# Difference planes stored one element further, second-block stores a body sooner, and input in 512 KB transfers

### What does this kernel compute?

```python
def _L0_conv_ref(x, filters, w1, b1):
    ...
    xr = x.reshape(Bb * C, 1, Hh, Ww)
    kern = filters.reshape(SO * 2, 1, K, K)
    feat = jax.lax.conv_general_dilated(xr, kern, window_strides=(1, 1), padding=[(pad, pad), (pad, pad)],
                                        dimension_numbers=('NCHW', 'OIHW', 'NCHW'))
    feat = feat.reshape(Bb, C, SO, 2, Hh, Ww)
    mag = jnp.sqrt(feat[:, :, :, 0] ** 2 + feat[:, :, :, 1] ** 2)
    mag = jnp.swapaxes(mag, -1, -2)
    mag = mag.reshape(Bb, C * SO, Hh, Ww)
    y = jnp.einsum('oc,bchw->bohw', w1, mag) + b1[None, :, None, None]
    ...

x = x + _L0_conv_ref(_gn(x), ...)
x = x + _L1_conv_ref(_gn(x), ...)
x = x + _L2_conv_ref(_gn(x), ...)
x = x + _L3_conv_ref(_gn(x), ...)
```

### What does the change do?

The first kind of difference planes is stored at column 4 of its rows, not 3; the difference pass and the direct pass read that kind one column further (4 or 8, and 4). A load is 2184 elements (4368 bytes) a run, not 2180. For image 0, the stores of the fourth and fifth chunk of channels take bodies 4 to 8, not 4 to 9; the stores of the second block and of the seam rows are issued with bodies 9 to 14, not 10 to 15. The input of images 1 to 3 comes in 12 transfers of 512 KB, one for each of bodies 16 to 27, not in 24 of 256 KB, two for each.

```diff
@@ -57,7 +57,7 @@
 NG = B * NQ
 CQ = C // 2
 HROWS = QR // 2
-LOAD = QRUN + 4
+LOAD = QRUN + 8
 LW_BODY = 25
 TWIDE = QRUN + 80
 YH = HR // 2
@@ -431,9 +431,9 @@
                 bottom = 4 - r if block == 1 and yh == 1 else 0
                 buf, row = (HL, kind * AREA + ZROWS + a - top) if block == 0 else (HL1, kind * AREA1)
                 rows = top + r1 - r0 + bottom
-                early = 3 if top and kind == 1 else 0
-                n = early + rows * ROW + (8 if bottom else 0)
-                first = LEAD + (YH * yh + r0 + 3 + r - top) * ROW + (3 if kind == 1 else 0) - early
+                early = 4 if top and kind == 1 else 0
+                n = early + rows * ROW + (12 if bottom else 0)
+                first = LEAD + (YH * yh + r0 + 3 + r - top) * ROW + (4 if kind == 1 else 0) - early
                 if kind == 0:
                     to = bass.AP(planes_x, (b * C + c0) * XPL * PLANE + r * COPIES * PLANE + first,
                                  [[XPL * PLANE, c1 - c0], [PLANE - 1, COPIES], [1, n]])
@@ -499,8 +499,8 @@
 
             def later_input(n):
 
-                sp.dma_start(X[:, NPIX + n * CHUNK:NPIX + (n + 1) * CHUNK],
-                             xt[:, NPIX + n * CHUNK:NPIX + (n + 1) * CHUNK]).then_inc(xt_in[n // NCH], 16)
+                sp.dma_start(X[:, NPIX + n * (2 * CHUNK):NPIX + (n + 1) * (2 * CHUNK)],
+                             xt[:, NPIX + n * (2 * CHUNK):NPIX + (n + 1) * (2 * CHUNK)]).then_inc(xt_in[n // (NCH // 2)], 16)
 
             sp.wait_ge(zeros_set, 2)
             for i in range(6):
@@ -523,17 +523,19 @@
                 if 2 <= n < 4:
                     for i in range(3 * (n - 2), 3 * (n - 1)):
                         chunk_out(2, i)
-                elif 4 <= n < 10:
+                elif 4 <= n < 7:
                     for i in range(2):
-                        chunk_out(3 + (n - 4) // 3, (n - 4) % 3 * 2 + i)
-                elif 10 <= n < 16:
-                    if n % 2 == 0:
-                        sp.wait_ge(staged, staged_by(0, 1, (n - 10) // 2))
-                    half_planes(n - 10, 1, 0)
-                    seam(n - 10, 0, SEAM, half_out[3])
-                elif n < 28:
-                    later_input(2 * (n - 16))
-                    later_input(2 * (n - 16) + 1)
+                        chunk_out(3, (n - 4) * 2 + i)
+                elif 7 <= n < 9:
+                    for i in range(3):
+                        chunk_out(4, (n - 7) * 3 + i)
+                elif 9 <= n < 15:
+                    if n % 2 == 1:
+                        sp.wait_ge(staged, staged_by(0, 1, (n - 9) // 2))
+                    half_planes(n - 9, 1, 0)
+                    seam(n - 9, 0, SEAM, half_out[3])
+                elif 16 <= n < 28:
+                    later_input(n - 16)
                 if n in REST:
                     seam(REST.index(n), SEAM, BLOCK[0][1], half_out[1])
                 if n == CQ + 8:
@@ -1147,7 +1149,7 @@
                             x_sums(i * 4 + (2 * par - 3))
 
                         for b in range(1, B):
-                            ve.wait_ge(xt_in[b - 1], 16 * NCH)
+                            ve.wait_ge(xt_in[b - 1], 16 * NCH // 2)
                             advance_pairs(g, 2 * b - 1, 2 * b + 1, two_sums)
                         ve.wait_ge(x_stat, (B - 1) * NCH)
                         aggregate(mv, B - 1, bstx)
@@ -1560,7 +1562,7 @@
                                 for img in range(2):
                                     last = nc.tensor.matmul(
                                         quadrant(bank, half, img), fwx[64 * t:64 * t + 64, buf, wt, 2 * kt + ri, :],
-                                        window(buf, img, t, half, h, 4 * kt + (0 if t else 3)),
+                                        window(buf, img, t, half, h, 4 * kt + (0 if t else 4)),
                                         start=False, stop=kt == wt == 1,
                                         skip_group_check=True)
                 if kts[-1] == 1:
@@ -1576,7 +1578,7 @@
                             for img in range(2):
                                 last = nc.tensor.matmul(
                                     quadrant(c_bank[ri], half, 1 - img), fwx[64 * t:64 * t + 64, buf, wt, 12 + ri, :],
-                                    window(buf, img, t, half, h, 3), start=False, stop=turn == wt == 1)
+                                    window(buf, img, t, half, h, 3 if t else 4), start=False, stop=turn == wt == 1)
                 last.then_inc(conv_done, 1)
 
             def mix(par, joint):
```

### Where does the old version spend its time?

The page is one execution under the profiler, slowest core; times in us unless marked ns, Lnnn a source line. Parts: engine busy times, 40 slices in busy tenths (PEclk is TensorE's granted clock), DMA queues, the critical chain, the costliest instruction groups (busy, mean ns, idle before and its releaser), DMA issues.

```text
span 2493.9 us, 180885 instructions
## 1 busy us (share of the span) xinstructions
PE 2343.2 (94%) x80492; PEld 1555.1 (62%) x80492; DVE 1847.5 (74%) x3315; ACT 1629.6 (65%) x2941; POOL 285.1 (11%) x199
## 2 busy tenths in 40 slices
PE   4999899999999999999999999999999988999765
PEld 2556566666666667666666676666566656675455
DVE  6658787877777777677777767676798778867658
ACT  3667677777777777777777777777777752212340
POOL 0100021111000000010000000000132002223112
PEclk9999999999999999999999999999999989999888
DMA  6889989987888888778888888987777750100213
GB/s 205 246 260 298 259 272 304 306 271 218 246 256 259 268 260 264 220 220 248 258 262 268 264 250 234 254 239 219 210 211 211 217 183 4 60 4 2 77 44 137
DMA packets 164743, 529.41 MB, mean 212 GB/s; under 512 B 40400, under 2 KB 41228, under 8 KB 163728
## 3 DMA queue, kind: packets, MB, share of 16 engines
q1 hardware_dynamic: 164400, 527.68, 71.0%
q0 software_dynamic: 224, 0.06, 0.0%
HBM read 459.79 MB, written 67.78 MB: 212 GB/s over the span
## 4 chain that ended last, share of the span: by engine, by line
PE 85%; DVE 7%; DMA 3%; issue 2%; SPq 2%; ACT 1%; DVEq 0%; ACTq 0%
PE pc L1561 26%; PE pc L1546 17%; PE py L1590 9%; PE pn L1577 8%; PE pw L1577 5%; PE pc L1673 4%; PE pw L1548 4%; PE pn L1548 4%; PE pc L1689 3%; PE py L1673 2%; DMA patch<-planes_d 2%; SPq L484 1%; DMA X<-xt 1%; DVE R L1449 1%; DVE mhl L1085 1%
## 5 line engine op out<-in xcount | busy, mean ns | idle before, releaser
L1561 PE MATMUL pc<-patch,fwx 64*32 64x512 f16 x24576 | 854.9, 380 | 17.7 <-DMA patch<-planes_d 11.7
L1079 DVE TENSOR_TENSOR sqr<-sqr,sqi 128x512 f32<-128x512 f32 x768 | 486.2, 688 | 434.5 <-ACT sqi L800 420.0
L1546 PE MATMUL pc<-patch,fwx 64*32 64x512 f16 x12288 | 724.5, 378 | 5.6 <-DMA patch<-planes_x 5.5
L1087 DVE TENSOR_TENSOR mhl<-mag,mhl 128x512 f16<-128x512 f32 x768 | 621.7, 810 | 26.3
L1561 PEld LDWEIGHTS pc<-patch,fwx 64*32 64x32 f16 x24576 | 452.4, 92 | 254.7 <-issue 36.6
L1546 PEld LDWEIGHTS pc<-patch,fwx 64*32 64x32 f16 x12288 | 400.1, 92 | 216.8 <-issue 52.5
L808 ACT ACTIVATE mag<-sqr 128x512 f32<-128x512 f32 x768 | 458.3, 631 | 17.5 <-DVE sqr L1079 17.4
L1577 PE MATMUL pn<-patch,fwx 64*32 64x512 f16 x6144 | 437.0, 383 | 0.9 <-issue 0.9
L1577 PE MATMUL pw<-patch,fwx 64*32 64x512 f16 x6144 | 437.0, 383 | 0.0
L1548 PE MATMUL pn<-patch,fwx 64*32 64x512 f16 x6144 | 387.8, 379 | 0.0
L1548 PE MATMUL pw<-patch,fwx 64*32 64x512 f16 x6144 | 386.4, 377 | 0.0
(11 more groups left out here) (220 smaller groups left out, 2254.7 us busy)
## 6 DMA issues: line engine op xcount, KB each, us to landing
patch<-planes_x SPq DMA_DIRECT2D x1024, 136.2 KB, 4.2
patch<-planes_d SPq DMA_DIRECT2D x1024, 136.2 KB, 2.7
patch<-planes_d SPq DMA_DIRECT2D x256, 545.0 KB, 5.5
planes_d<-HL SPq DMA_DIRECT2D x12, 714.0 KB, 6.9
out<-X SPq DMA_DIRECT2D x32, 256.0 KB, 2.8
X<-xt SPq DMA_DIRECT2D x24, 256.0 KB, 6.2
planes_d<-HL SPq DMA_DIRECT2D x16, 374.0 KB, 6.2
planes_x<-HL SPq DMA_DIRECT2D x6, 714.0 KB, 7.3
```

What stands on the lines that cost most here:

```text
L1079: nc.vector.tensor_tensor(sqr[:, p, :], sqr[:, p, :], sqi[:, p, :], ALU.add).then_inc(power_done, 1)
L1087: ins = nc.vector.tensor_tensor(mhl[:, par, 1, ORDER[i], :], mag[:, ORDER[i], :], mhl[:, par, 0, ORDER[i], :], ALU.subtract)
L1546: nc.tensor.matmul(quadrant(re_bank[ri], half, img), fwx[rows, buf, wt, 4 + 2 * kt + ri, :], moving, start=first, stop=kt == wt == 1)
L1561: last = nc.tensor.matmul(quadrant(bank, half, img), fwx[64 * t:64 * t + 64, buf, wt, 2 * kt + ri, :], window(buf, img, t, half, h, 4 * kt ...
```

### How long did it take before?

| what | value |
|---|---|
| median of 3 runs | 2493.43 us (2490.78 to 2499.3) |
| the profiled execution: its own time, its span | 2495.82 us, 2493.9 us |
| TensorE matmul, busy | 2343.2 us, 94% of the span |
| VectorE, ScalarE, GpSimd, busy | 1847.5, 1629.6, 285.1 us |
| moved by DMA | 529.41 MB, 164743 packets, 71.0% of 16 engines' span on the main queue |
| the chain of work that ended last | PE 85%, DVE 7%, DMA 3%, issue 2% |
| difference pass (L1561), matmuls and busy | 24576, 854.9 us |
| direct pass (L1577, `pn` and `pw`), matmuls | 6144 each, mean 383 ns of one |
| loads from `planes_d`: 1024 of 136.2 KB, 256 of 545.0 KB | 2.7 and 5.5 us from issue to landing |
| loads from `planes_x`: 1024 of 136.2 KB | 4.2 us |

### Did it help?

New time over old: 0.9935, so faster.

The changed kernel takes 2483.28 us (median of 14 runs, 2475.54 to 2495.09), the kernel before 2499.45 us in the same comparison (14 runs, 2490.78 to 2512.67). The ratio is 0.9935, with a 95% interval of 0.9915 to 0.9955: faster by 0.65%, 16 us. The profiled execution after has a span of 2472.7 us, 21.2 us less than the one before.

The account below looks back on a forecast made before the run. The prediction took TensorE to set the time where the change acts, busy 499.92 of 500 us. From 2493.4 us it took 1 us for pace and 4 us for the start: 2488 us, range 2474 to 2499 us.

Parts of the forecast that it names:

- the pace of TensorE: Matmul rounds of the direct pass: even instead of odd columns for half of it, at most about 4 us, counted as 1 us.
- the start: Before 340 us, where TensorE waits 17.2 us for patch loads: spreading the transfers was to gain 4 us.
- beyond 0.3%: Whole kernel: the case of being faster by over 0.3%, given a chance of 0.36.
- less than 0.3%: Whole kernel: the case of a time within 0.3% of before, given a chance of 0.55.
- The difference pass shows nothing, so only the direct pass can.: Convolution bodies: even and difference passes both take 0.218 us a round, the direct pass 0.223 us, 0.005 us more.
- bound of 4 us: Direct pass: 7.7 us over 6 rounds in 256 bodies; half of it made even, so at most about 4 us.
- The slower of two concurrent halves may set the round.: Direct pass, only half of it made even: the reason to count 1 us of at most about 4 us.
- Spreading can take back a quarter of 17.2 us.: TensorE's waits for patch loads, all before 340 us: spread transfers were to win back 4 us.
- Three stores in one body and 512 KB transfers hold up the loads.: Patch loads in a full DMA: half of 17.2 us added, to 2502 us; slower by over 0.3% had 0.09.

### Why was the prediction right in its number and wrong in its reason?

The forecast was 2488 us (2474 to 2499 us), made of 1 us for the pace of TensorE and 4 us for the start. Measured was 2483.28 us, a gain of 16 us; it lies in the range, but beyond 0.3%, where the forecast held less than 0.3% the likeliest (0.55 against 0.36), and about 10 of the 16 us came from the term that was put at 1 us. That 2488 lies so near is in part luck: the forecast started from 2493.43 us, the median of three runs, and the kernel before took 2499.45 us over 14.

**The main cause.** The first kind of difference planes was read by TensorE from windows that never start at a multiple of 16 bytes, and after the shift 8 of its 18 rounds a body do. With the shift alone the kernel took 2489.54 us against 2499.34 us (ratio 0.9960), and 36380 matmuls ran between 500 and 1500 us, 36388 with the whole change, 36088 before. Its trace is 1.7 us ahead of the one before at body 64, and from there the lead grows evenly, to 10.8 us at body 224 of 256; it is 10.0 us at the end of the last. Outside that stretch the lead does not grow, so the whole is less than 128 pairs x 0.123 = 15.7 us. A round takes 215 to 216 ns if its window starts at a multiple of 16 bytes, 220 to 225 ns if not. This was turned both ways in the even pass of the changed kernel, with the columns that it reads moved off those the reference needs: one column off, all its rounds took 222 ns or more and the 12 us came back (2495.68 us); two columns off, a multiple of 4 bytes, it cost nearly as much (2492.65 us); with all its starts on 16 bytes all rounds took 215 to 216 ns, up to the step into the next pass, and 36504 matmuls ran in the same stretch (2474.73 us in four runs, an interval that overlaps that of the changed kernel).

**Which windows these are.** A row of the image is 272 bytes, 17 x 16, and its low half begins 136 bytes in, 8 past a multiple of 16. Columns 0, 4 and 8 are 0, 8 and 16 bytes, so of the high and the low half one always starts on 16 bytes and the other 8 past: the turns of 215 and 222 ns. Columns 3 and 7 are 6 and 14 bytes, and neither half of the numbers ever starts on 16. In a body one half of the partitions had 24 of 30 rounds of convolution off a multiple of 16 (6 even, 12 difference, 6 direct), the other 18. The shift brought the 24 down to 16, and the slower half is now the one with 18: 6 rounds fewer a body, 12 a pair, at 7 ns 0.084 us. The pair lost 0.123 us; where the rest comes from is open. The trace prints no addresses: that the buffer itself begins on 16 bytes is inferred from the turns, of which the first, at column 0 of the high half, is a fast one. The SBUF page of the Trainium skill ("SBUF — State Buffer", Door 1: The DMA port swizzle) says that SBUF has 16-byte lines and that an access that crosses to a new one pays a penalty; by that, as an estimate, a window row of 128 bytes touches eight lines from a multiple of 16 and nine from elsewhere. The traces agree with that in which rounds are slow; no run here looks inside a read.

**"The difference pass shows nothing, so only the direct pass can."** This is the step that failed. It took the even pass, 0.218 us a round, as the pace without a price; half of its rounds already paid it. And it read one body, one with the longer mix, in which the difference pass is 1.31 us before and after; in the other body of the pair it was 1.336 us and became 1.309 us. In the body with the longer mix, the second of a pair, the halves have drifted apart, and the first start of each round is then that of the half that leads. The direct pass shows it, since its two tiles are written by one half each: before, the half with the first kind of differences started 57 to 59 ns behind the other, and after it starts 47 to 55 ns ahead. The lag of the half behind is paid at the end of the mix: the last round to the next body's first matmul took 0.346 us and now takes 0.295 us. The bound of 4 us for this term was thus too low; by the first start of each round the pair's 0.123 us is 0.040 in the four direct passes, 0.027 in the one difference pass, 0.052 in the longer mix with its handoff, and little elsewhere.

**"The slower of two concurrent halves may set the round."** This was the reason for counting 1 us of the 4, and it fails too. After the change one half or the other is still off 16 bytes in every round in which it was before (24 of 30 a body), so that a rule by the round gives no gain at all. The matmuls of a round slip against each other: their eight starts lie within 23 ns at the beginning of a pair and 97 ns in the mix at its end, 71 ns after the change. In the second step of the first direct pass the shifted half took 215 ns and the other 223 ns, side by side. So the sums over a pair count, not each round. Leaving the other half of the direct pass at column 3 did not take the gain away: the half that had 24 slow rounds was the one to shorten.

**"Spreading can take back a quarter of 17.2 us."** About right, though weakly measured. With the order and the larger input alone the ratio was 0.9982 (0.9959 to 1.0004), 4.5 us, and in the profile of the whole change the waits for loads fell from 17.2 to 13.1 us. What went is a wait of 6.1 us in the queue of loads for the stores that body 16 reads; with the stores' order alone it was gone too, and body 18 began 3.6 us sooner, with the order and the larger input 4.8 us sooner. How much of that reaches the end differs between executions: with the whole change body 48 began 5.4 us sooner, with the order and the larger input alone 3.6 us later, in one profile each. The share of the 512 KB transfers stays open.

**"Three stores in one body and 512 KB transfers hold up the loads."** In part it happened: in the traces with the new order body 14 begins 2.5 to 3.8 us later than before (158.1 us with the whole change, 155.6 us before). By body 18 this is more than made up. The loads of 4368 bytes changed nothing: 2499.84 us against 2499.34 us with them alone.

**The sum.** Ratios of the parts, 0.9960 x 0.9982 x 0.9990, give 0.9932; the whole has 0.9935. The profiled span fell by 21.2 us, 5 us more than the medians. By the end of the convolutions the trace is 15.6 us ahead, and the rest lies in the layers behind them, which the change leaves alone; from there to the end the nine traces here need 443.6 to 456.0 us.

### What carries over to other kernels?

Start the moving operand's windows at a multiple of 16 bytes where a layout can be chosen: pad rows and half rows to a multiple of 16 bytes, and store data that is read at an offset shifted so that the offset falls there; for a 64-element float16 row it was 7 ns in 222. Here the row pitch is a multiple of 16 bytes, so that all eight rows of a window start alike; no run here changes the pitch. Where two halves of the partitions run side by side, count the slow rounds of each over the whole loop body and shorten the half that has more. On an engine that is 100% busy read the instructions in a stretch and the mean step by place in the loop, over many bodies; one body's timeline at 10 ns hid an effect of 0.8%.

### What did the runs show of the hardware that was not expected?

- A matmul's rate on 512 columns depends on where its float16 rows of 64 start: 215 to 216 ns a round on 16 bytes, 220 to 225 ns at 2, 4, 6, 8 or more bytes past, with little difference among these (even pass 2.668 us at columns 2 and 6, 2.680 us at 1 and 5). The page "TensorE: Matmul & The Clock Gate" of the Trainium skill gives 215.7 ns for back-to-back matmuls of 512 columns at the higher clock (in "Wait — 56ns, not 53.3ns?"); the rounds on 16 bytes agree with that, the others do not.
- Two halves of the partitions that run side by side keep a pace of their own: in the same rounds of the direct pass the shifted half stepped by 223 and 215 ns, the other by 222 and 223 ns, and which half led changed with the shift.
- Six slow rounds more or fewer a body moved the pair by 0.123 us (shift), 0.117 us (odd even pass) and 0.114 us (columns 2 and 6), but six fewer from there only by 0.048 us. The first three are above 12 x 7 ns = 0.084 us, the last below; where the difference lies beside the handoff at the end of the mix is open.
- Weight loads were busy for 779.18 us of 1000 with columns 2 and 6 and for 654.90 us in the changed kernel, while the pace was that of before: the busy time of the weight loads says nothing here of the time.
